# Causal attention with a gated FFN on eight cores: slot transposes by DMA, three score buffers, one bank of sums, weighted sums one batch later

**Trace summary.** One profiled execution on the slowest core, in us unless ns is written; L12 is line 12 of the kernel. 1 busy time (PEld: TensorE's weight loads), 2 busy tenths in 40 slices (PEclk: granted clock), 3 DMA queues, 4 the chain that ended last, 5 costly groups with the idle time before them and its releaser, 6 DMA issues.

```text
span 1323.3 us, 31480 instructions; the slowest of 8 cores (1316.3 to 1323.3 us)
## 1 busy us (share of the span) xinstructions
PE 1231.4 (93%) x12672; PEld 712.5 (54%) x12672; DVE 505.8 (38%) x1013; ACT 686.3 (52%) x777; POOL 241.1 (18%) x256
## 2 busy tenths in 40 slices
PE   2779989989899899999999889999899989998997
PEld 1555665756657566576675454444344434443443
DVE  5875343252442434424236646512211222122122
ACT  4657878868688687888886551111311121112111
POOL 2025122041230412300007578400000000000000
PEclk9999999999999899999999999999999999999999
DMA  8767537063280631810002126731343144314411
GB/s 269 230 200 251 174 93 244 2 218 119 80 258 2 202 135 37 288 62 2 3 2 79 52 65 223 259 124 48 129 158 112 48 142 146 110 61 137 154 32 64
DMA packets 52238, 165.85 MB, mean 125 GB/s; under 512 B 5760, under 2 KB 6016, under 8 KB 52096
## 3 DMA queue, kind: packets, MB, share of 16 engines
q1 hardware_dynamic: 52096, 163.83, 38.1%
HBM read 136.55 MB, written 27.26 MB: 124 GB/s over the span
## 4 chain that ended last, share of the span: by engine, by line
PE 84%; DVE 8%; issue 3%; ACT 3%; DMA 1%; SPq 0%; DVEq 0%; ACTq 0%
PE psA L659 24%; PE psB L678 13%; PE psB L488 11%; PE psA L530 11%; PE psB L561 9%; PE psB L478 9%; PE psB L582 4%; DVE pt L836 2%; DVE bst_sb L766 2%; ACT pt L722 2%; DMA xt<-x 1%; PE psB L576 1%; DVE rg L849 1%; DVE bsr L866 1%; PE psA L458 1%
## 5 line engine op out<-in xcount | busy, mean ns | idle before, releaser
L722 ACT ACTIVATE pt<-psA 128x1024 bf16<-128x1024 f32 x576 | 529.9, 973 | 151.5 <-PE psA L530 148.0
L659 PE MATMUL psA<-x2t,gu 128*128 128x512 bf16 x1536 | 340.0, 383 | 12.1 <-DVE hT L956 12.1
L659 PEld LDWEIGHTS psA<-x2t,gu 128*128 128x128 bf16 x1536 | 150.7, 99 | 194.5 <-issue 20.2
L488 PE MATMUL psB<-xatt,wsl 128*128 128x512 bf16 x768 | 199.4, 390 | 7.0 <-DVE kt L789 6.2
L561 PEld LDWEIGHTS psB<-vg,pt 128*128 128x128 bf16 x4352 | 174.3, 98 | 58.2 <-issue 20.0
L561 PE MATMUL psB<-vg,pt 128*128 128x65 bf16 x4352 | 189.3, 194 | 11.8 <-DVE pt L836 11.4
L743 ACT ACTIVATE sil<-psA 128x512 bf16<-128x512 f32 x96 | 57.0, 597 | 266.8 <-PE psA L659 266.7
L530 PE MATMUL psA<-qt,kt 64*128 64x256 bf16 (+1 forms) x2304 | 184.7, 268 | 6.5 <-ACT pt L722 3.3
L678 PE MATMUL psB<-wd,hT 128*128 128x512 bf16 x768 | 166.4, 379 | 0.0
L956 DVE TENSOR_TENSOR hT<-sil,psA 128x512 bf16<-128x512 bf16 x96 | 65.7, 687 | 262.1 <-ACT sil L743 262.1
L478 PE MATMUL psB<-wsl,xatt 128*128 128x128 bf16 x2048 | 133.6, 219 | 0.2
(11 more groups left out here) (57 smaller groups left out, 605.9 us busy)
## 6 DMA issues: line engine op xcount, KB each, us to landing
gu<-gub SPq DMA_DIRECT2D x96, 512.0 KB, 4.0
xt<-x SPq DMA_DIRECT2D x32, 512.0 KB, 6.1
stage<-wqkv SPq DMA_DIRECT2D x24, 512.0 KB, 5.4
stage<-wgate SPq DMA_DIRECT2D x24, 512.0 KB, 5.7
stage<-wup SPq DMA_DIRECT2D x24, 512.0 KB, 5.9
gub<-wbf SPq DMA_DIRECT2D x48, 256.0 KB, 4.5
stage<-wdown SPq DMA_DIRECT2D x24, 512.0 KB, 5.8
rowbuf<-x SPq DMA_DIRECT2D x16, 512.0 KB, 3.5
```

The costliest lines, as they stand in the source:

```text
L488: i = t.matmul(bank, w, rhs, start=(dc == 0), stop=(dc == DC - 1))
L659: m = t.matmul(psA[:, 2 * (n % 2) + w, :], gu[:, n % 4, w, dc, :], x2t[:, c, dc, :], start=(dc == 0), stop=(dc == DC - 1))
L722: a.activation(out=dst, in_=src, func=AF.Exp, scale=0.125)._wait_ge(qk_ok, tile + 1).then_inc(exp_ok, 1)
```

**Timings so far.**

| | us |
|---|---|
| median of 3 runs | 1323.81 (1323.66 to 1475.6) |
| the profiled execution, its own time | 1324.84 |
| its span (slowest core) | 1323.3 |
| spans of the 8 cores | 1316.3 to 1323.3 |
| TensorE matmul busy | 1231.4 (93%) |
| ScalarE busy | 686.3 (52%), of it 529.9 the exp of the scores, 973 ns each |
| VectorE busy | 505.8 (38%) |
| GpSimd busy | 241.1 (18%) |
| DMA, mean over the span | 125 GB/s |

**Reference program.**

```python
# x: (4, 4096, 1024) f32
def attn(x):                       # rmsnorm, 16 heads of 64, causal, gated
    x = rmsnorm(x, norm_w)
    q = x @ Wq; k, v = split(x @ Wkv)
    sim = causal(q @ k.T * 64 ** -0.5)
    out = softmax(sim) @ v
    out = sigmoid(x @ Wg)[..., None] * out
    return out @ Wout              # heads side by side: 1024 columns
def ffn(x):                        # int weights / 127, hidden 3072
    return (silu(x @ w_gate.T) * (x @ w_up.T)) @ w_down.T
x = x + layernorm(attn(layernorm(x)))
x = x + layernorm(ffn(layernorm(x)))
```

**Modification.**

- The transposes of a slot on TensorE and the copy on VectorE go; SyncE issues `dma_start_transpose` from `on` to `oall` for each slot, and `on` has four buffers in place of two.
- The freed PSUM banks: score tiles rotate through three pairs of banks in place of two, the sums have one bank in place of two, the pieces of projection one. Exp tiles have six buffers in place of four.
- TensorE computes the weighted sums of batch b - 1, not of b, behind the scores of b + 1 and the pieces of b. VectorE normalizes a slot two batches after its last one, in place of one. The output projection's parts in the last group stand one batch later.
- SyncE's list mixes slot transposes with the loads and stores of weights: 1, 1, 2, 2, 3, 3, 3, 0 weight units after the slots 0 to 7 of a group.

```diff
+ROWS_BY_SLOT = ((), (), (), (2, 3), (4, 5), (6, 7, 8, 9), (10, 11, 12, 13), ())
+UNITS_BY_SLOT = (1, 1, 2, 2, 3, 3, 3, 0)
-for _j, _first in enumerate((3, 7, 11, 15, 19, 23, 30)):
+for _j, _first in enumerate((4, 8, 12, 16, 20, 24, 31)):
...
-X2_BY_BATCH = {27: 0, 28: 1, 29: 2, 34: 3}
-STATS2_BY_BATCH = {15 + k: k for k in range(4)}
+X2_BY_BATCH = {28: 0, 29: 1, 30: 2, 35: 3}
+STATS2_BY_BATCH = {16 + k: k for k in range(4)}
...
-        on = sb(top, "on", [128, 2, 2, 128], BF16)
+        on = sb(top, "on", [128, 4, 2, 128], BF16)
...
+        pt = sb(att, "pt", [128, 6, 1024], BF16)
         wsl = sb(att, "wsl", [128, 2, 3, DC, 128], BF16)
-        pt = sb(att, "pt", [128, 4, 1024], BF16)
...
-        psA = top.enter_context(nc.psum_tensor("psA", [128, 4, 512], F32))
-        psB = top.enter_context(nc.psum_tensor("psB", [128, 4, 512], F32))
+        ps = top.enter_context(nc.psum_tensor("ps", [128, 8, 512], F32))
...
+        def wait_slot(eng, slot):
+            eng.wait_ge(oall_ld[slot % 4], 16 * (slot // 4 + 1))
...
-        def o_block(slot):
-            return psB[:, slot % 2, 0:260].rearrange("p (s h c) -> p s h c", s=2, h=2)
+        def o_block():
+            return ps[:, 6, 0:260].rearrange("p (s h c) -> p s h c", s=2, h=2)
         def piece_bank(g, n):
-            return 1 if g == 0 and n % 2 else 2
+            return 5 if g == 0 and n % 2 else 7
...
-            for u in range(NFIRST_UNITS, len(WUNITS)):
+            def slot_to_cols(slot):
+                g, j = divmod(slot, NSB)
+                sp.wait_ge(on_ok, slot + 1)
+                sp.dma_start_transpose(
+                    oall[:, g, 256 * j:256 * j + 256].rearrange("p (s q) -> p s q", s=2),
+                    on[:, slot % 4].rearrange("p s c -> p (s c)")).then_inc(oall_ld[slot % 4], 16)
+            for u in range(NFIRST_UNITS, NFIRST_UNITS + DC):
                 load_unit(u)
-                store_unit(u - 2)
-            store_unit(len(WUNITS) - 2)
-            store_unit(len(WUNITS) - 1)
+            u = NFIRST_UNITS + DC
+            for slot in range(NSB * (NG - 2)):
+                slot_to_cols(slot)
+                for _ in range(UNITS_BY_SLOT[slot % NSB]):
+                    load_unit(u)
+                    store_unit(u - 2)
+                    u += 1
+            store_unit(u - 2)
+            store_unit(u - 1)
+            for slot in range(NSB * (NG - 2), NSB * (NG - 1)):
+                slot_to_cols(slot)
...
+            sp.wait_ge(proj_ok, NPIECE * NG)
             load_row(0)
             load_row(1)
...
-            for i in range(2, NOWN):
+            for j in range(NSB):
+                slot_to_cols(NSB * (NG - 1) + j)
+                for i in ROWS_BY_SLOT[j]:
+                    sp.wait_ge(x1_ok, i - 1)
+                    load_row(i)
...
-                            m = t.matmul(psA[:, 2 * k + h, kk * nq:kk * nq + nq],
+                            m = t.matmul(ps[:, 2 * (tile % 3) + h, kk * nq:kk * nq + nq],
...
-                            if tile >= 2 and kk == 0 and h == 0:
-                                m._wait_ge(exp_ok, tile - 1)
+                            if tile >= 3 and kk == 0 and h == 0:
+                                m._wait_ge(exp_ok, tile - 2)
...
-                    if i == 0 and slot >= 2:
-                        t.wait_ge(on_ok, slot - 1)
+                    if i == 0 and slot >= 1:
+                        t.wait_ge(on_ok, slot)
...
-            def to_cols(g, j):
-                slot = NSB * g + j
-                t.wait_ge(on_ok, slot + 1)
-                if slot:
-                    t.wait_ge(oall_ok, slot)
-                bank = psB[:, 3, :].bitcast(BF16)
-                for s in range(2):
-                    i = t.transpose(bank[:, s * 128:(s + 1) * 128], on[:, slot % 2, s, :],
-                                    identb[:])
-                i.then_inc(t2_ok, 1)
...
-                if slot_of(b - 2):
-                    to_cols(*slot_of(b - 2))
...
-                weighted(b)
+                if b >= 1:
+                    weighted(b - 1)
+            weighted(NBATCH - 1)
...
-                if hc == 0:
-                    to_cols(NG - 1, NSB - 1)
-                elif hc in (1, 2):
+                if hc in (1, 2):
                     if hc == 1:
-                        t.wait_ge(oall_ok, NG * NSB)
+                        wait_slot(t, NG * NSB - 1)
...
-                if tile >= 4:
-                    a.wait_ge(pv_ok, tile - 3)
-                src = psA[:, 2 * k:2 * k + 2, :]
-                dst = pt[:, tile % 4, :].rearrange("p (h q) -> p h q", h=2)
+                if tile >= 6:
+                    a.wait_ge(pv_ok, tile - 5)
+                src = ps[:, 2 * (tile % 3):2 * (tile % 3) + 2, :]
+                dst = pt[:, tile % 6, :].rearrange("p (h q) -> p h q", h=2)
...
-                if slot >= 2:
-                    v.wait_ge(t2_ok, slot - 1)
-                rows = o_block(slot)
+                if slot >= 4:
+                    wait_slot(v, slot - 4)
+                rows = o_block()
...
-            def copy_slot(g, j):
-                v.wait_ge(t2_ok, NSB * g + j + 1)
-                v.tensor_copy(oall[:, g, 256 * j:256 * j + 256],
-                              psB[:, 3, :].bitcast(BF16)[:, 0:256]).then_inc(oall_ok, 1)
...
-                if slot_of(b - 1):
-                    chain = normalize_slot(*slot_of(b - 1), chain)
                 if slot_of(b - 2):
-                    copy_slot(*slot_of(b - 2))
+                    chain = normalize_slot(*slot_of(b - 2), chain)
```

More of the change, by code:

```diff
@@ L148, in build_program @@
         on_ok = sem("on_ok")
-        t2_ok = sem("t2_ok")
-        oall_ok = sem("oall_ok")
+        oall_ld = [sem(f"oall_ld{k}") for k in range(4)]
         xr_ld = [sem(f"xr_ld{k}") for k in range(2)]
@@ L226, in build_program @@
         sil = sb(ffn, "sil", [128, 2, 512], BF16)
-        sb(ffn, "ffn_hole", [128, 576], F32)
         rowbuf = sb(ffn, "rowbuf", [128, 2, D], F32)
@@ L252, in tp_bank @@
         def tp_bank(t):
-            return psA[:, t % 4, :].bitcast(BF16)
-        def o_block(slot):
-            return psB[:, slot % 2, 0:260].rearrange("p (s h c) -> p s h c", s=2, h=2)
+            return ps[:, t % 4, :].bitcast(BF16)
+        def o_block():
+            return ps[:, 6, 0:260].rearrange("p (s h c) -> p s h c", s=2, h=2)
         def piece_bank(g, n):
-            return 1 if g == 0 and n % 2 else 2
+            return 5 if g == 0 and n % 2 else 7
         @block.sync
@@ L337, in sp_program @@
                 load_gu(n)
-            for i in range(2, NOWN):
+            for j in range(NSB):
[3 more added lines that the diff above has]
+                    load_row(i)
+            for i in (NOWN - 2, NOWN - 1):
+                n = 4 + i - (NOWN - 2)
                 sp.wait_ge(x1_ok, i - 1)
                 load_row(i)
[L341 to L344, removed]
+                sp.wait_ge(gu_ok, n - 3)
+                load_gu(n)
             def store_rows(i):
@@ L464, in project @@
                 seq = NPIECE * g + n
-                bank = psB[:, piece_bank(g, n), :]
+                bank = ps[:, piece_bank(g, n), :]
                 if half == 0:
@@ L496, in gate_tiles @@
                     for dc in range(DC):
-                        m = t.matmul(psB[:, 3, i * H:(i + 1) * H], own_tile(xatt[:, dc, :], i),
+                        m = t.matmul(ps[:, 4, i * H:(i + 1) * H], own_tile(xatt[:, dc, :], i),
                                      wgh_sb[:, dc, :], start=(dc == 0), stop=(dc == DC - 1))
@@ L520, in scores @@
                     t.wait_ge(proj_ev, NPIECE * g + (NKQ if g else NPIECE))
+                if b == 0:
+                    t.wait_ge(gate_exp, 1)
                 for k in range(2):
@@ L560, in weighted @@
                                 c0 = 512 * h + kk * nq + (0 if half else 128 * s)
-                                m = t.matmul(o_block(slot)[:, s, h, :],
-                                             pt[:, tile % 4, c0:c0 + 128],
+                                m = t.matmul(o_block()[:, s, h, :],
+                                             pt[:, tile % 6, c0:c0 + 128],
                                              vg[:, g % 2, kb, 65 * h:65 * h + 65],
@@ L567, in weighted @@
                     m.then_inc(pv_ok, 1)
-            def to_cols(g, j):
-                slot = NSB * g + j
-                t.wait_ge(on_ok, slot + 1)
-                if slot:
-                    t.wait_ge(oall_ok, slot)
-                bank = psB[:, 3, :].bitcast(BF16)
-                for s in range(2):
-                    i = t.transpose(bank[:, s * 128:(s + 1) * 128], on[:, slot % 2, s, :],
-                                    identb[:])
-                i.then_inc(t2_ok, 1)
             def out_project(i, h, part, bank):
                 for c in range(4 * part, 4 * part + 4):
-                    m = t.matmul(psB[:, bank, :], oall[:, c, i * 128:(i + 1) * 128],
```

(68 more changed lines are left out.)

**Effect.** Change in run time: -1.6%.

| | us |
|---|---|
| before, median | 1323.84 |
| after, median of 4 runs | 1302.12 (1301.05 to 1303.97) |
| ratio | 0.9838, 95% interval 0.9819 to 0.9857 |
| the profiled execution's span, slowest core | 1299.5 (before 1323.3) |
| spans of the 8 cores | 1289.9 to 1299.5 |

The changed kernel is 21.7 us faster, 1.6%. One correction to the part ahead of the prediction: attention does not begin at about 200 us but at 103.5 us, as the first exp shows in both traces.

The account below looks back on a forecast made before the run. TensorE was taken to bound the kernel where the change acts; savings of 18.9 (transposes), 2 (waits) and 18 (group-start stall), less 3 added, made 36 us, so 1288 us, range 1268 to 1311.

Parts of the forecast that it names:

- 18.9 for the transposes: Slot transposes leave TensorE's sequence: 76 matmuls take 11.2 us, so all 128 take 18.9 us, counted as saved.
- 2 for waits: Waits of TensorE before the slot transposes, 5.1 us in the stretch read; 2 us entered the sum as saved.
- 18 for the stall at a group's start: Scalings beside masks cost 4.8 us per group, some 29 us for six; delay, third score buffer and load order return 18.
- 3 for what the change adds: The last slot's DMA, which must land within the first FFN block, and the batch added at the end cost about 3 us.
- third score buffer: At group starts, counted with delayed weighted sums and spread scalings in one gain of about 18 us.
- Normalization on one bank: Next slot's sums wait for a normalization chain of estimated 1.3 us, against about 1.6 us of cover: mostly hidden, narrowly.
- The rival in which every slot lost 1 us: Masks and evacuations push VectorE's normalization 1 us past its cover in each of 64 slots: 1352 us; slower overall, chance 0.09.
- Elsewhere it has two batches or more of slack: Slot transposes by DMA, apart from the last slot's, have at least two batches to land; no row showed a DMA transpose.
- The slot for which the prediction had feared, the last one: The last slot's DMA transpose has to land within the first FFN block; with the added batch, about 3 us.

**Why the prediction was right in its number and wrong in its terms.**

1288 us with a range of 1268 to 1311 was forecast, 1302.12 measured: inside the range, with 21.7 us gained for the 36 expected. A gain of over 2% had been held likelier (0.60) than the 1.6% that came. That the time fell into the range is in part luck, because errors of both signs met in the sum of 18.9 for the transposes, 2 for waits, 18 for the stall at a group's start, less 3 for what the change adds.

- **Main cause of the gain.** The weight loads are spread over the slots, so GpSimd's three weight scalings no longer run back to back at a group's start beside VectorE's masks. With this alone the old kernel took 1301.1 us (ratio 0.9801), 22.7 us less, which is the whole net gain; one of the middle groups of heads went from 84.0 to 79.1 us. The prediction had read this stall at 4.8 us per group, closely, and booked 18 us for its relief. That term was somewhat too small, and it shared the credit between load order, delay and third score buffer. The new order also spreads the DMA traffic, which was not tried apart; but the waits that TensorE lost with it were for VectorE's masks (7.3 to 2.1 us in groups 1 to 6) and normalizations (8.5 to 0), and when the scalings met again, the two masks took 3.65 us again.
- **What the delay does.** With the scalings put together again in the changed kernel, about 12 us came back: some 2.5 us per group in place of 4.9, so the delay and the third score buffer between them hide about half of the collision. With the delay of the weighted sums undone and the loads spread, the kernel took 1308.3 us; the delay is worth about 6 us.
- **The transposes, 18.9 us: the step that failed first.** The prediction multiplied the busy time of the transposes by their number. Removing them from TensorE in the old kernel with spread loads left a middle group at 79.2 us (79.1 with them). In the timeline of the kernel before, two of them are busy for 0.29 us, but the next weight load starts 0.07 us behind theirs:

```profile
506.25 0.11 PEld L576 LDWEIGHTS psB<-identb_sb,on 128*128 128x128 bf16 x2 [0.21 <-issue]
506.25 0.29 PE L576 MATMUL psB<-identb_sb,on 128*128 128x128 bf16 x2
506.32 0.94 PEld L478 LDWEIGHTS psB<-wsl,xatt 128*128 128x128 bf16 x16
506.38 1.06 PE L478 MATMUL psB<-wsl,xatt 128*128 128x128 bf16 x16
```

  What they held up is 0.07 to 0.13 us a slot (506.32 or 506.38 less 506.25), an estimated 4 to 8 us in all 64. In the middle groups even that did not show: TensorE was busy 3.3 us less in four of them (312.7 to 309.4 us) and waited as much more. The 2 us added to this term, part of 5.1 us of waits in front of the transposes, belonged to the stall: with the loads spread and the transposes still on TensorE no such wait was left in groups 1 to 6.
- **The third score buffer** had no number of its own in the sum. Going from the two-buffer kernel with DMA transposes to three buffers, six exp tiles and one bank of sums took 2.9 us off four middle groups on the slowest core, 5.1 us by the median of the eight.
- **Normalization on one bank, "mostly hidden, but narrowly": right in the middle groups.** TensorE's waits for it in four of them come to 2.1 us; in the last group they are 4.9 us, the longest 1.6. The rival in which every slot lost 1 us, 1352 us, did not happen.
- **"Elsewhere it has two batches or more of slack", 3 us in all: the step that failed second.** This was said of the DMA that now transposes a slot: it would land in time. The prediction counted batches from the normalization and not what SyncE had in front of the transpose. At the last group's start that was 3 MB of rows and FFN weights, on the same queue. TensorE waited 8.2 us for the first slot; the last group became 11.4 us longer. With those loads moved behind the transpose the changed kernel takes 1292.4 us, 9.7 us less. The slot for which the prediction had feared, the last one, showed no wait for its DMA; another late in the group showed one of 1.25 us.

In TensorE's clock: before, the 14 us around a group's start were granted 0.88, after 1.00; so each gap cost its length and then a slower stretch.

The Trainium skill, "SBUF — State Buffer", section "SBUF: two separate sides", says that VectorE and GpSimd share a port pair by exclusive lock, which a VectorE instruction with two SBUF inputs needs too when GpSimd reads SBUF. The traces agree: beside a scaling of about 2 us the masks (two SBUF inputs) went from 0.42 to about 1.8 us each and the small gate multiply (two SBUF inputs) from 0.16 to 1.57 us, while an evacuation from PSUM stayed at 0.69 us. The Trainium skill, "DMA: Bandwidth & Descriptors", section "Queues, rings and completion order", says that each DMA engine takes a ring's descriptors in order. That agrees with a slot transpose that landed in 2.3 us as a rule and in 7.6 us at most, behind 3 MB.

**What to carry to other kernels.**

Before any work is moved off an engine, look at where operations with two inputs in SBUF meet on GpSimd and VectorE: a re-ordered list of loads was worth as much here as all of a large restructuring. Price a short matmul by how far it moves the next one in the timeline, not by its busy time times its count. And when a DMA takes over a step that an engine did, write down everything that its queue holds in front of it at each of its uses; in the stages where loads come in bulk it needs to be issued ahead of them.

**What the runs showed of the hardware.**

- A DMA transpose of 128 x 256 bf16 within SBUF landed 2.3 us after its issue (median of 64), and cost SyncE 1.16 us to issue, against 0.33 to 0.5 us for most of the 512 KB loads.
- The first eight 512-column matmuls of the output projection took 1.90 us before the change, at a granted clock of 1.00, and 3.57 us behind the wait of 8.2 us. That wait is not the whole reason: with the loads moved and no wait in front they took 3.07 us, at a clock of 0.50. In the changed kernel the clock was down to 0.51 from 653 to 656 us, behind 6 us in which TensorE was busy 3.56 us.
- In the profiled execution of the kernel with the scalings together, core 3 stayed at a granted clock of 0.81 from 110 to 200 us, with TensorE busy 87.8 of 90 us, while core 4 had 1.00 in the same stretch. From the first exp of the scores to the end of the first group it took 89.2 us for core 4's 80.5. Why this core was held down isn't shown.
